# Prologue loads, GpSimd's share of tile 0, and the last tile's dense part in two halves

**Profile.** How to read it: one execution, slowest core, us unless ns; L and a number is a source line. 1 busy time by engine, 2 the same in 40 slices (tenths; PEclk the granted TensorE clock), 3 DMA queues, 4 the chain that set the end, 5 groups by cost and what they waited for, 6 DMA issues and landing times.

```text
span 1147.0 us, 13253 instructions
## 1 busy us (share of the span) xinstructions
PE 1027.7 (90%) x3736; PEld 513.7 (45%) x3736; DVE 999.1 (87%) x1099; ACT 625.1 (55%) x1214; POOL 935.7 (82%) x540
## 2 busy tenths in 40 slices
PE   3576689999999999999999999999999989897978
PEld 1222134446453544446454644446444634455535
DVE  4699799999999999999999899999999899994322
ACT  4564675548655775557655675567564554443120
POOL 1699999888999899888999899899999989884000
PEclk9796589999999999999999999999999999898989
DMA  5999899997989798998989798979988888740000
GB/s 185 222 223 218 198 255 247 243 205 197 222 180 216 171 237 186 211 187 222 203 189 214 177 234 187 210 174 236 203 192 191 187 202 185 164 93 19 0 1 19
DMA packets 119864, 209.44 MB, mean 183 GB/s; under 512 B 16816, under 2 KB 25456, under 8 KB 119536
## 3 DMA queue, kind: packets, MB, share of 16 engines
q1 hardware_dynamic: 117920, 204.37, 79.3%
q0 software_dynamic: 1152, 4.19, 1.0%
q10 hardware_dynamic: 720, 0.04, 0.0%
HBM read 179.70 MB, written 12.06 MB: 167 GB/s over the span
## 4 chain that ended last, share of the span: by engine, by line
PE 54%; POOL 16%; issue 14%; ACT 7%; DVE 6%; DMA 1%; SPq 1%; POOLq 0%; DVEq 0%; ACTq 0%
PE p_r L512 17%; PE p_r L501 13%; POOL h_s L1111 9%; PE p_r L507 7%; PE p_y L467 6%; PE p_dt L456 5%; POOL bt_s L1087 4%; DVE h_s L902 3%; PE p_r L518 2%; ACT p_dt L614 2%; PE p_r L487 2%; ACT tok L663 2%; PE p_r L482 1%; ACT tok L661 1%; POOL rs L1067 1%
## 5 line engine op out<-in xcount | busy, mean ns | idle before, releaser
L1111 POOL TENSOR_TENSOR h_s<-h_s,c_s 128x1024 f32<-128x1024 f32 x256 | 603.8, 2363 | 57.8 <-DVE h_s L902 47.8
L614 ACT ACTIVATE p_dt<-p_dt,an_s 128x512 f32<-128x512 f32 x400 | 260.7, 659 | 271.0 <-PE p_dt L456 270.2
L902 DVE TENSOR_TENSOR_SCAN h_s<-p_dt,carry,bt_s 128x512 f32<-128x512 f32 x256 | 318.8, 1268 | 6.5 <-ACT p_dt L614 5.7
L902 DVE TENSOR_TENSOR_SCAN h_s<-p_dt,bt_s 128x512 f32<-128x512 f32 x256 | 302.9, 1208 | 19.3 <-ACT p_dt L614 14.4
L456 PE MATMUL p_dt<-kdt,pick_s 128*128 128x512 f32 x400 | 252.8, 646 | 53.9 <-DVE h_s L902 40.5
L1087 POOL TENSOR_TENSOR bt_s<-bt_s,b_s 128x1024 f32<-128x1024 f32 x104 | 245.8, 2364 | 14.3 <-DMA bt_s<-dx_rows 9.3
L512 PE MATMUL p_r<-nT,w_s 128*128 128x512 f32 x512 | 236.5, 601 | 0.6
L885 DVE TENSOR_TENSOR bt_s<-bt_s,p_b 128x1024 f32<-128x1024 f32 x152 | 182.4, 1200 | 9.2 <-DMA bt_s<-dx_rows 9.2
L501 PE MATMUL p_r<-nT,gu_s 128*128 128x512 f32 x352 | 165.8, 605 | 5.9 <-ACT nT L814 5.9
L456 PEld LDWEIGHTS p_dt<-kdt,pick_s 128*128 128x128 f32 x400 | 78.6, 200 | 192.5 <-DVE h_s L902 107.7
L467 PE MATMUL p_y<-h_s,ysel_s 128*32 128x512 f32 x1024 | 143.6, 634 | 17.1 <-POOL h_s L1111 16.9
(11 more groups left out here) (90 smaller groups left out, 782.5 us busy)
## 6 DMA issues: line engine op xcount, KB each, us to landing
bt_s<-dx_rows SPq DMA_DIRECT2D x512, 256.0 KB, 5.9
dtr_s<-dt_rows SPq DMA_DIRECT2D x224, 128.0 KB, 6.5
kdt<-st_dt SPq DMA_DIRECT2D x64, 128.0 KB, 5.6
tok<-in_x SPq DMA_DIRECT2D x8, 512.0 KB, 7.7
xr_s<-xb_s SPq DMA_DIRECT2D x64, 64.0 KB, 5.6
b_s<-xb_s SPq DMA_DIRECT2D x64, 64.0 KB, 5.1
dx_rows<-dx_s SPq DMA_DIRECT2D x16, 256.0 KB, 6.1
xo<-in_x SPq DMA_DIRECT2D x8, 512.0 KB, 3.8
```

What stands on the lines that cost most here:

```text
L614: A(p_dt[DT_BANK[u]][:, :], dt_in, ACT.Exp, scale=an_s[:, c:c + 1]).then_inc(a_dA, 1)
L902: V.tensor_tensor_scan(h_s[:, u % 8, :], p_dt[DT_BANK[u]][:, :], bt_s[:, u % 16, :], carry[:, u:u + 1] if par else 0.0, ALU.mult, ALU.add) ...
L1111: G.tensor_tensor(h_s[:, two, :], h_s[:, two, :], c_s[:, h, :].unsqueeze(1).broadcast_to([P, 2, T]), ALU.mult)\
```

**Timings so far.**

| what | before |
|---|---|
| time, median of three | 1164.66 us |
| profiled execution, its time | 1149.84 us |
| its span | 1147.0 us |
| TensorE matmul busy | 1027.7 us (90%) |
| VectorE busy | 999.1 us (87%) |
| ScalarE busy | 625.1 us (55%) |
| GpSimd busy | 935.7 us (82%) |
| granted TensorE clock, mean | 0.955 |

**Reference program.**

```python
def _mamba(u, ...):
    z, x, Bc, Cc, dt_raw = jnp.split(u @ in_proj_w.T, splits, axis=-1)
    dt = softplus(dt_raw @ dt_proj_w.T + dt_proj_b)
    # step t: h = exp(dt_t * A) * h + (dt_t * x_t) * B_t ; y_t = sum_n h * C_t  (256 channels x 32 states)
    y = (_selective_scan(x, dt, A, Bm, Cm) + x * D_param) * silu(z)
    return y @ out_proj_w.T
h = u + _mamba(_rmsnorm(u, norm1_w), ...)                # u = _layernorm(x)
x = x + h + silu(xn @ gate_w.T) * (xn @ up_w.T) @ down_w.T   # xn = _rmsnorm(h, norm2_w), 704 hidden
y = _layernorm(x)
out = x + fwht(silu(y @ W1.T) * (y @ W3.T)) @ W2.T       # 1024 hidden
```

**Modification.**

- In the prologue SyncE also loads the output weights, the gate/up weights and tile 0's x for the residual (xo). The constant `pick` isn't loaded any more but made by VectorE from the identity, right after the first statistics.
- The store of dx_rows for the first half of tile 0 is issued before the second group of b_s copies.
- In tile 0 GpSimd makes 10 pairs and VectorE 22; in all other tiles it is 13 and 19 as before.
- The last tile's dense part is written anew. It goes in two halves of 256 tokens (a = 0 and 1), interleaved in the order of TAIL, through seven PSUM banks. GpSimd's last product of states is split in two, and the halves of the output are stored by SyncE.

```diff
-POOL_PAIRS = [0, 3, 5, 9, 11, 13, 16, 19, 21, 24, 25, 27, 29]
+POOL_FIRST = [0, 3, 6, 9, 13, 16, 19, 22, 26, 29]
+POOL_ODD = [0, 3, 5, 9, 11, 13, 16, 19, 21, 24, 25, 27, 29]
+POOL_EVEN = [0, 3, 5, 9, 11, 13, 16, 19, 21, 24, 25, 27, 29]
...
+TAIL = (
+    [("out", 0, 0), ("out", 1, 0), ("hT", 0, 0), ("gu", 0, 0), ("gu", 0, 1), ("hT", 1, 0)]
+    + [("gu", 0, f) for f in range(2, GB + 1)] + [("gu", 1, 0), ("gu", 1, 1), ("down", 0, 0)]
+    + [("gu", 1, f) for f in range(2, GB + 1)] + [("xT", 0, 0), ("w", 0, 0), ("w", 0, 1), ("down", 1, 0)]
+    + [("w", 0, f) for f in range(2, HB)] + [("xT", 1, 0), ("w", 1, 0), ("w", 1, 1), ("w2", 0, 0)]
+    + [("w", 1, f) for f in range(2, HB)] + [("w2", 1, 0)])
+TAIL_BANKS = 7
...
-            body(LAST + 1, 0, False, False, True)
...
-            sp.dma_start(bt_s[:, 0:4, :].rearrange("p a b -> p (a b)"), pick).then_inc(l_w["pick"], 16)
             sp.dma_start(ysel_s[:, :], ysel).then_inc(l_w["ysel"], 16)
+            sp.dma_start(out_s[:, :, :], out_w).then_inc(l_w["out"], 16)
+            sp.dma_start(xo[:, :, :], rows(x_t, 0)).then_inc(l_xo, 16)
+            for k in range(KD):
+                sp.dma_start(gu_s[:, k, :, :], gu_w[:, k, :, :]).then_inc(l_w["gu"], 16)
...
                 load_b(0, 0)
+                keep_rows(0, 0, 0)
                 load_b(0, 1)
-                keep_rows(0, 0, 0)
...
-                if i == 0 and u == 48:
-                    sp.dma_start(out_s[:, :, :], out_w).then_inc(l_w["out"], 16)
-                if (i, u) in ((0, 60), (1, 1)):
-                    sp.dma_start(gu_s[:, i, :, :], gu_w[:, i, :, :]).then_inc(l_w["gu"], 16)
...
+            def tail():   # TensorE
...
+                    elif stage in ("gu", "w"):
+                        pe.wait_ge(t_cp, a + 1 if stage == "gu" else a + 3)
+                        for j in range(2 if (stage, f) == ("gu", GB) else 4):
+                            part, c = j // 2, j % 2
...
+                            ins = nc.tensor.matmul(ps[:, half(part)], weights, nT[:, c, half(a)], start=(c == 0),
+                                                   stop=(c == 1))
+                    else:
+                        n = GB + 1 if stage == "down" else HB
+                        pe.wait_ge(t_hd, tail_count(TAIL.index(("gu", a, GB) if stage == "down" else ("w", a, HB - 1)),
+                                                    "gu", "w"))
...
             def keep_pick():
 
-                dve.wait_ge(l_w["pick"], 16)
-                V.tensor_copy(pick_s[:, :, :].rearrange("p a b -> p (a b)"),
-                              bt_s[:, 0:4, :].rearrange("p a b -> p (a b)")).then_inc(w_pick, 1)
+                dve.wait_ge(l_w["ident"], 16)
+                V.tensor_tensor(pick_s[:, :, :].rearrange("p a (c n) -> p (a c) n", n=NS),
+                                ident_s[:, 0:64].unsqueeze(2).broadcast_to([P, 64, NS]),
+                                ident_s[:, 64:P].unsqueeze(2).broadcast_to([P, 64, NS]), ALU.add).then_inc(w_pick, 1)
...
+                    if i == LAST and u == U - 2:
+                        pool.wait_ge(v_sc, i * U + u + 1)
+                        G.tensor_tensor(h_s[:, u % 8, :], h_s[:, u % 8, :], c_s[:, 1, :], ALU.mult).then_inc(t_h62, 1)
```

More of the change, by code:

```diff
@@ L28 @@
 PAIRS = U // 2
-POOL_PAIRS = [0, 3, 5, 9, 11, 13, 16, 19, 21, 24, 25, 27, 29]
-DVE_PAIRS = [k for k in range(PAIRS) if k not in POOL_PAIRS]
+POOL_FIRST = [0, 3, 6, 9, 13, 16, 19, 22, 26, 29]
+POOL_ODD = [0, 3, 5, 9, 11, 13, 16, 19, 21, 24, 25, 27, 29]
+POOL_EVEN = [0, 3, 5, 9, 11, 13, 16, 19, 21, 24, 25, 27, 29]
 RUN = 4
@@ L34, with pool_pairs, dve_pairs, pool_made @@
 B_SLOT = 30
+def pool_pairs(i):
+    return POOL_FIRST if i == 0 else POOL_ODD if i % 2 else POOL_EVEN
+def dve_pairs(i):
+    return [k for k in range(PAIRS) if k not in pool_pairs(i)]
+def pool_made(i, k):
+    return sum(len(pool_pairs(t)) for t in range(i)) + made(pool_pairs(i), k)
+def dve_made(i, k):
+    return i * PAIRS + k + 1 - pool_made(i, k)
 def made(pairs, k):
@@ L106, with tail_count @@
 BANK = {step[:2]: q % RING for q, step in enumerate(PLAN)}
+TAIL = (
[5 more added lines that the diff above has]
+TAIL_BANKS = 7
+N2 = T // 2
+def tail_count(q, *stages):
+    return sum(row[0] in stages for row in TAIL[:q + 1])
 def build(nc, x, in_w, dt_w, dt_b, a_log, d_par, out_w, gu_w, down_w, n1, n2, w1, w3, w2, ident, pick, ysel, had, out):
@@ L176, in build @@
         ring = [bank(f"p_r{k}") for k in range(RING)]
-        l_w = {w: sem(f"lw_{w}") for w in ("an", "par", "in", "ident", "dtw", "pick", "ysel", "had", "out", "gu", "down",
+        l_w = {w: sem(f"lw_{w}") for w in ("an", "par", "in", "ident", "dtw", "ysel", "had", "out", "gu", "down",
                                           "w13")}
@@ L212, in build, with half, th_slot @@
         g_hc, g_r, g_r2, g_r3, g_dx, g_hx = (sem(f"g_{n}") for n in ("hc", "r", "r2", "r3", "dx", "hx"))
+        t_mm, t_yf, t_yz, t_add, t_sq, t_ve, t_pow, t_rs, t_no, t_cp, t_th, t_ga, t_hd, t_xo, t_st, t_mv, t_h62, l_end = (
+            sem(n) for n in ("t_mm", "t_yf", "t_yz", "t_add", "t_sq", "t_ve", "t_pow", "t_rs", "t_no", "t_cp", "t_th",
+                             "t_ga", "t_hd", "t_xo", "t_st", "t_mv", "t_h62", "l_end"))
+        tail_bank = ring + p_dt + [p_b]
+        end_res = res[:, LAST % 2]
+        def half(a):
+            return slice(N2 * a, N2 * a + N2)
+        def th_slot(n, rows_in):
+            return th_s[0:rows_in, n % 4 // 2, half(n % 2)]
         dx_rows = nc.dram_tensor("dx_rows", [2, 2, P, T], F32).ap()
@@ L274, in load_run @@
                     sp.wait_ge(l_rows, kept_rows)
-                if known(t) and t == 0 and r == 0:
-                    sp.wait_ge(w_pick, 1)
                 if r >= 4 or from_tile(t, 1):
@@ L380, in body @@
                             load_run(i + r // 16, par if r < 16 else 1 - par, r % 16)
-                    if units and u == XO_SLOT:
+                    if units and i >= 1 and u == XO_SLOT:
                         if from_tile(i, 1):
@@ L405, in _ @@
             bodies(sp, body)
-            sp.wait_ge(l_out, 16 * TILES)
+            for a in range(2):
+                sp.wait_ge(t_add, 5 + a)
+                dst = out_t[bass.ds(LAST * T + N2 * a, N2), :].rearrange("(s p) d -> p s d", p=P)
+                sp.dma_start(dst, end_res[:, 2 * a:2 * a + 2, :]).then_inc(l_end, 16)
+            sp.wait_ge(l_out, 16 * LAST)
+            sp.wait_ge(l_end, 32)
         @block.tensor
@@ L572, in _ @@
             pe.wait_ge(l_w["in"], 16)
+            def tail():
+                pe.wait_ge(t_h62, 1)
+                sum_states(LAST, 15)
+                pe.wait_ge(v_bt, dve_made(LAST, PAIRS - 1))
+                pe.wait_ge(v_sc, TILES * U)
+                pe.wait_ge(v_fa, LAST * HB)
+                pe.wait_ge(v_hd, LAST * HB)
+                pe.wait_ge(v_o, LAST * 2)
+                for q, (stage, a, f) in enumerate(TAIL):
+                    ps = tail_bank[q % TAIL_BANKS]
+                    r = q - TAIL_BANKS
+                    if r >= 0:
+                        if TAIL[r][0] in ("gu", "w"):
+                            pe.wait_ge(t_hd, tail_count(r, "gu", "w"))
+                        elif TAIL[r][0] in ("hT", "xT"):
+                            pe.wait_ge(t_cp, tail_count(r, "hT", "xT"))
+                        else:
+                            pe.wait_ge(t_add, tail_count(r, "out", "down", "w2"))
+                    if stage == "out":
+                        pe.wait_ge(v_yz, LAST * 2 + 1)
+                        pe.wait_ge(t_yz, a + 1)
+                        for j in range(4):
+                            s, c = 2 * a + j // 2, j % 2
+                            ins = nc.tensor.matmul(ps[:, D * (j // 2):D * (j // 2) + D], zs_s[:, c, P * s:P * s + P],
+                                                   out_s[:, c, :], start=(c == 0), stop=(c == 1))
+                    elif stage in ("hT", "xT"):
+                        pe.wait_ge(t_no, tail_count(q, "hT", "xT"))
+                        for j in range(4):
+                            ins = nc.tensor.transpose(ps[:, P * j:P * j + P],
+                                                      tok[:, 2 * a + j % 2, P * (j // 2):P * (j // 2) + P], ident_s[:, :])
+                    elif stage in ("gu", "w"):
+                        pe.wait_ge(t_cp, a + 1 if stage == "gu" else a + 3)
+                        for j in range(2 if (stage, f) == ("gu", GB) else 4):
+                            part, c = j // 2, j % 2
+                            if stage == "gu":
+                                weights = gu_s[:, c, 2 * f + part, :]
+                            else:
+                                weights = (w3_s if part else w1_s)[:, c, P * f:P * f + P]
+                            ins = nc.tensor.matmul(ps[:, half(part)], weights, nT[:, c, half(a)], start=(c == 0),
+                                                   stop=(c == 1))
+                    else:
```

(181 more changed lines are left out.)

10 lines of the change are left out of this document (3 added, 7 removed).

**After the run.** The kernel now needs 1.2% less time.

The changed kernel took 1142.85 us (median of four runs, 1141.07 to 1145.03) against 1161.63 us for the kernel before in the same comparison (four runs, 1152.59 to 1165.96). The ratio is put at 0.9883, with a 95% interval of 0.9838 to 0.9928: 1.2% faster. It differs from the quotient of the two medians (0.984, or 18.8 us) and from that of the fastest runs (0.990): with four runs of the kernel before that lie 13 us apart, the size is known no better than the interval says. The profiled execution took 1142.64 us with a span of 1140.6 us.

The account below looks back on a forecast made before the run. Two stages were taken to matter: tile 0's scan and the dense tail after the last scan. Start 1.5, tile 0 4 and tail 3.5 make 9 us less, about 12 with relieved row loads: 1153 us, range 1138 to 1162.

Parts of the forecast that it names:

- the front: Before the tail: 1.5 us less at the start, 4 in tile 0, and some relief of row loads in tiles 0 and 1.
- Waits before the transposes, 8 us less: Tail: in halves, about 3 us of TensorE's 4.9 us first norm wait go, and nearly all of the second's 5.95.
- Slow matmuls after the waits, 2 us less: Tail: TensorE runs slower after each norm wait; with the waits cut, 2 us less of slow matmuls.
- Narrow matmuls, 7 us more: Tail: 108 wide matmul instructions at 0.434 us become 216 narrow ones at 0.248 us, 7 us more.
- Splitting GpSimd's last pair and the gating, 2 us less: Tail: doing GpSimd's last pair and the gating in parts gives 2 us.
- The last hidden block complete before the last product, 1.5 us more: Tail: the last hidden block now has to be complete before the last product starts, 1.5 us more.
- Tail, net 3.5 us less: Dense part after the last scan: all gains and costs there net 3.5 us less, perhaps more if the clock holds.
- Tile 0, three pairs fewer on GpSimd, 4 us less: Tile 0's scan: 7.1 us off GpSimd, 3.6 us onto VectorE; nearly level, so about half the relief arrives, 4 us.
- the rival in the forecast: Tile 0: VectorE becomes the limit and pays its 3.6 us in full; part of the slower outcome, chance 0.04.
- Start, 1.5 us less: Prologue: dx_rows stored ahead of four b_s copies, so the first row load starts about 1.5 us earlier; added loads free.
- Weight loads out of tiles 0 and 1, 3 us less: Tiles 0 and 1: 1.5 MB of weight loads vanish, relieving row loads and raising the gain from 9 to about 12 us.
- The forecast's slow case, 1169 us: VectorE pays 3.6 us in tile 0; narrow matmuls at 0.30 us cost another 11 us in the tail; chance 0.04.

**Why the prediction was right, and where its steps were wrong.**

The forecast was 1153 us, 12 us less than before, in a range of 1138 to 1162; measured were 1142.85 us, and by the ratio 1.2% or 13.6 us less than the 1161.63 us of the comparison. The direction, the range and "within 2%" held. That the sum came so near was luck: it expected 3.5 us from the tail and 8.5 from the front (the start, tile 0, the row loads). The tail gave 10.9 us in the traces; the front gave 0.16%, or 1.8 us, not told apart from nothing.

**The main cause of the result is the rewritten tail.** With the tail alone the kernel took 1144.73 us against 1153.56 (ratio 0.9919); with everything but the tail it took 1153.22 (ratio 0.9984, interval 0.9951 to 1.0016). From the last scan to the end of the span it is 105.2 and 104.0 us in two traces of the kernel before, and 94.3 in those of the changed kernel and of the tail alone. With the halves kept but each stage done for both before the next, it is 98.9 us: of the 10.9 us, 4.6 come from the interleaving and 6.3 from the other parts of the rewrite.

- *Waits before the transposes, 8 us less* (about 3 before the first, 5 or more before the second): right in kind, too high in size. 4.91 us became 1.98 and another 1.10 just behind, and 5.95 became two waits of 0.84 us: 6.1 us less. With both halves of each stage run in plain order 3.92 us of the second wait came back, and a further wait of 2.10 us stood before the first ones.
- *Slow matmuls after the waits, 2 us less*: right. Over 14 us after the second norm the granted clock was 0.76 before and 1.00 after. Before, 64 wide matmuls took 29.84 us there; at the 13.47/31 us of the later ones they would have taken 27.8. After the first norm little changed: the first 16 narrow gate/up matmuls still took 5.27 us, against 3.62 for 16 later ones.
- *Narrow matmuls, 7 us more*: this step failed. The price of 0.248 us was taken from the down products, which include 64-row pieces and take 24 in 5.93 us after the change as well. The gate/up and w1/w3 products have no such pieces, and 24 of them took 5.34 us: 0.22 us, half of a wide one's 0.434. 216 x 0.22 us is 48 us, against 47 for the 108 wide ones. The row for the right price was in the same trace: the last 64 matmuls of 256 columns took 13.98 us. That the 64-row pieces make the difference is read from the shapes; no run leaves them out.
- *Splitting GpSimd's last pair and the gating, 2 us less*: 1.1 us, from the last scan to the first out product. The end from the last product to the end of the span, which the forecast left out, fell from 5.1 to 3.4 us, with half the output left to store and SyncE issuing it. The transposes, left out too, took 1.94 us twice before and 0.60 to 0.66 us four times after.
- *The last hidden block complete before the last product, 1.5 us more*: right, 1.48 us.
- *Tail, net 3.5 us less*: 10.9 us in the first pair of traces. The 7 us of the narrow matmuls, of which about 1 was paid, are most of the difference.
- *Tile 0, three pairs fewer on GpSimd, 4 us less*: this step failed. It took VectorE's 13 us of idle time for waits on GpSimd, but 8.2 of them were waits for ScalarE's exponentials and only 4.4 for the sums behind GpSimd's product. With 10 pairs instead of 13, all else equal, the first half of tile 0 took 64.2 us against 62.9 and the second 56.6 against 57.5: 0.4 us more in all. Over all traces the tile took 120.8 to 123.3 us with 10 pairs and 119.6 to 120.4 with 13. GpSimd was full in the second half only; in the first VectorE was the fuller, and the rival in the forecast, that it pays what it takes over in full, held there (one pair, 1.20 us, for 1.3 us).
- *Start, 1.5 us less*: not shown. The store went out 1.5 us earlier in the changed kernel's trace, the first row load 1.0 and the first scan 0.8 us earlier. But the first scan starts at 38.3 to 39.6 us in the five traces with the new order of the store and at 38.9 to 39.3 us in the three with the old one.
- *Weight loads out of tiles 0 and 1, 3 us less*: the mechanism is shown, the size isn't. With the loads in these tiles GpSimd waited 3.0 to 7.2 us for one load of rows in four traces, without them 1.1 us at most in four others. With them put back the kernel took 1146.12 us (ratio 0.9929) against 0.9883 for the whole change, intervals overlapping.

The forecast's slow case, 1169 us, doesn't add up either: 11 us in the tail and 7.6 in tile 0 (the 4 us not won, the 3.6 paid) on top of 1153 make 1172.

The two parts alone add up to 0.81% + 0.16% = 0.97%, and together they gave 1.17% (0.72 to 1.62); no effect of one part on the other is seen.

**What to carry to other kernels.**

A stage that runs alone at the end, in steps of product, norm and product, was worth cutting in halves along the tokens here: the other half's products filled most of the norm's wait and kept the clock up after the second norm (4.6 us). Steps on half the tokens, with what was rewritten beside them, brought 6.3 us more. The cut itself costs TensorE next to nothing as long as a narrow matmul takes the narrow share of time. Take the price of a narrower instruction from a row of the same shape that runs without gaps, not from a group that holds odd pieces. Before moving work off a full engine, look at the second fullest in each half of the stage: three pairs moved from GpSimd to VectorE left tile 0 no shorter. And before laying a few microseconds between two traces to a change, take a second trace of the kernel before.

**What the runs showed of the hardware.**

- A matmul of 256 columns in float32 costs half of one of 512, 0.22 against 0.43 us from start to start, though the profile's mean of one is 379 ns against 592 in stretches without a wait at full granted clock: the single times overlap, and only the pace tells the cost. A product shows as two instructions, so a full one of 512 columns takes 2 x 0.434 = 0.87 us. The Trainium skill ("FP8 and Floating Point Precision", section "TensorE Precision Notes") says that true FP32 makes four passes through the array; an estimate from that, 4 x 512 columns at 2.4 GHz, is 0.85 us, and the measured pace agrees.
- Two executions of the same instructions can agree within 0.1 us over 1,000 us (the changed kernel and its plain-order version, which are the same up to the last scan), while two of the kernel before ended their scans 9.0 us apart. A single pair of traces showed the scans 4.5 us slower after the change; that is within what two traces of the kernel before differ by.
- Weight loads that run beside the row loads delay these: one wait of GpSimd for a load of rows was 3.0 to 7.2 us in four traces with the weights loaded in tiles 0 and 1, and 1.1 us at most in four with 1.5 MB of weights and x moved to the prologue.
